# Clearing the semaphores of the first stages inside linear attention instead of behind a barrier after it

### Which function is being tuned?

```python
x = L0_attn_x
xn = _layernorm(x, axis=-1)
s = _L0_attn_ref(xn, ...)          # rotary, elu + 1, cumulative state over chunks of 64
g = _silu(_L0_ffn_ref(xn, ...))    # top 6 of 32 experts, and a shared expert
x = x + s * g
xn = _layernorm(x, axis=-1)
s = _L1_attn_ref(xn, ...)
g = _silu(_L1_ffn_ref(xn, ...))
x = x + s * g
return x
```

### What does the change do?

GpSimd clears the semaphores that the first normalisation, the routing and the experts took inside its program of linear attention, behind the first two fetches. The clearing of everything and the barrier after linear attention are gone. Semaphores that stages share, and those of linear attention itself, are no longer cleared or given back. The rarely taken branch for overfull experts clears its own, with a barrier, at its end.

```diff
@@ linear_attention, program of GpSimd
             pool.memset(v[:, :, :, P:W], 1.0).then_inc(ones_set, 1)
             fetch(0)
             fetch(1)
+            nc.clear_and_free_semaphores(m.past)
             pool.wait_ge(loaded, 16 * LOADS)
             sines(0)
             for j in range(NB):
@@ program
+                shared = len(taken)
                 layer_norm(nc, m, "ln0")
                 route_and_shared(nc, m)
                 experts(nc, m, "ex", range(E), False)
+                m.past = taken[shared:]
 
                 count = nc.values_load(m.more_count[0:1, 0:1])
                 with nc.If(count > 0):
+                    kept = len(taken)
                     experts(nc, m, "fx", range(E, NB_ALL), True)
                     combine_further(nc, m)
+                    nc.clear_and_free_semaphores(taken[kept:])
+                    nc.all_engine_barrier()
                 nc.end_ifs()
             linear_attention(nc, m)
 
-        nc.clear_and_free_semaphores(taken)
-        nc.all_engine_barrier()
```

### What did one profiled run look like?

The page is one execution under the profiler, slowest core; times in us unless marked ns, Lnnn a source line. Parts: engine busy times, 40 slices in busy tenths (PEclk is TensorE's granted clock), DMA queues, the critical chain, the costliest instruction groups (busy, mean ns, idle before and its releaser), DMA issues. The chain is left out here.

```text
span 721.1 us, 11535 instructions; the slowest of 8 cores (712.1 to 721.1 us)
## 1 busy us (share of the span) xinstructions
PE 570.5 (79%) x4397; PEld 355.6 (49%) x4397; DVE 506.6 (70%) x744; ACT 339.0 (47%) x446; POOL 295.8 (41%) x223
## 2 busy tenths in 40 slices
PE   0599889999999999945899888770690627869996
PEld 0477436777777777712455444440470314434443
DVE  5599873799987878712599788863897656867413
ACT  1543335889777767600345444452501311145772
POOL 0344272633465641016158999963348311100000
PEclk9879989999999999978899999965596677989998
DMA  8495064999999999349035554532961571010000
GB/s 238 154 280 193 2 187 119 302 298 329 315 321 317 328 322 335 125 102 265 3 113 179 160 159 154 161 127 55 318 240 39 77 82 27 1 62 2 3 2 31
DMA packets 47598, 117.66 MB, mean 163 GB/s; under 512 B 8219, under 2 KB 11931, under 8 KB 43152
## 3 DMA queue, kind: packets, MB, share of 16 engines
q1 hardware_dynamic: 38576, 91.21, 41.6%
q0 software_dynamic: 8960, 25.63, 11.7%
HBM read 99.56 MB, written 20.48 MB: 166 GB/s over the span
## 5 line engine op out<-in xcount | busy, mean ns | idle before, releaser
L661 POOL DMA_INDIRECT ex_xg<-rows_scratch,m_tokens x64 | 97.5, 1524 | 100.6 <-PE bank L812 78.5
L751 DVE SCALAR_TENSOR_TENSOR ex_wl<-m_ex_stage,ex_wh 128x2048 f16<-128x2048 f32 x32 | 73.5, 2296 | 20.6 <-ACT ex_wh L682 12.1
L62 PE MATMUL bank<-ex_xT,ex_wh 128*128 128x256 f16 x256 | 69.8, 273 | 0.0
L63 PE MATMUL bank<-ex_xT,ex_wl 128*128 128x256 f16 x256 | 69.8, 273 | 0.0
L61 PE MATMUL bank<-ex_xT,ex_wh 128*128 128x256 f16 x256 | 69.8, 273 | 0.0
L996 POOL DMA_INDIRECT la_parts<-y_scratch,m_slots x48 | 60.0, 1249 | 14.0 <-issue 13.3
L682 ACT ACTIVATE ex_wh<-m_ex_stage 128x2048 f16<-128x2048 f32 x32 | 60.9, 1902 | 4.1 <-PEq L230 4.1
L1658 DVE TENSOR_REDUCE m_mx<-bank 128x1 f32<-128x512 f32 (+2 forms) x96 | 48.1, 551 | 16.7 <-PE bank L1760 13.4
L61 PE MATMUL bank<-m_la_parts,m_xhl 128*128 128x512 f16 x96 | 38.4, 400 | 17.3 <-POOL la_v L1025 10.0
L1635 ACT ACTIVATE m_stage<-bank 128x1024 f32<-128x1024 f32 (+3 forms) x64 | 40.9, 649 | 22.1 <-PE bank L1779 14.8
L61 PE MATMUL bank<-ex_wh,ex_hh 128*128 128x512 f16 x128 | 48.5, 379 | 0.0
(11 more groups left out here) (285 smaller groups left out, 1543.5 us busy)
## 6 DMA issues: line engine op xcount, KB each, us to landing
m_ex_stage<-in_WE SPq DMA_DIRECT2D x34, 1024.0 KB
y_scratch<-ex_y SPq DMA_DIRECT2D x32, 512.0 KB
m_x<-in_x SPq DMA_DIRECT2D x16, 256.0 KB, 3.9
la_side<-in_w1T SPq DMA_DIRECT2D x8, 512.0 KB, 6.2
la_side<-in_w2T SPq DMA_DIRECT2D x8, 512.0 KB, 6.3
m_stage<-in_w1T SPq DMA_DIRECT2D x4, 1024.0 KB, 13.7
m_stage<-in_w2T SPq DMA_DIRECT2D x4, 1024.0 KB, 15.0
rows_scratch<-ln_xt SPq DMA_DIRECT2D x8, 256.0 KB, 2.2
```

Of the source, the lines that this page charges most:

```text
L62: pe.matmul(out, w_hi, x_lo, start=False, stop=False, **kw)
L63: return pe.matmul(out, w_lo, x_hi, start=False, stop=stop, **kw)
L661: pool.indirect_dma_start(xg[:, t % XR, :], None, m.rows_dram, bass.IndirectOffsetOnAxis(ap=m.tokens[:, at:at + 1], axis=0), **bound).then ...
L751: dve.scalar_tensor_tensor(wl[:, i % WR, :], stage[:, i % SR, :], WS, wh[:, i % WR, :], ALU.mult, ALU.subtract).then_inc(w_lo, 1)
```

### How long did it take before?

| | |
|---|---|
| median of 3 runs | 724.01 us (722.06 to 741.67) |
| profiled execution, time | 722.92 us |
| profiled execution, span of the slowest core (core 6) | 721.1 us |
| spans of the 8 cores | 712.1 to 721.1 us |
| PE / DVE / ACT / POOL busy | 79% / 70% / 47% / 41% |
| linear attention, first GpSimd instruction | 319.8 us |
| second normalisation, first instructions | 499.5 us |

### What was predicted before the run?

Nothing but waits was taken to bound the kernel where the change acts. The sum was 724.0 - 1.4 (removed drain, clear, barrier) + 4.5 (late sines) = 727.1 us; predicted 727 us, range 720.5 to 731.

### Did it help?

Faster: a run takes 0.57% less time than it did.

The change made the kernel faster by about half a per cent. The median of eight runs was 720.13 us (716.58 to 721.45), that of eight runs of the kernel before 724.53 us (722.06 to 745.93). The ratio to the kernel before is 0.9943, with a 95% interval from 0.9915 to 0.9971, so between 2.1 and 6.2 us less. Timed again in more rounds it was 0.9935 (0.9891 to 0.9979). Some executions of either kernel ran some per cent longer, with the cores of one die at a lower granted clock, and the ratios and mean spans of this text leave them out.

The account below looks back on a forecast made before the run.

Parts of the forecast that it names:

- strongest rival: GpSimd's new drain doesn't wait for the gathers' transfers, costs 0.3 us, the clear hides entirely: 722.6 us; no separate chance given.
- What the change takes away: Behind linear attention: second drain, 0.83 us clear and barrier, all engines idle, 1.4 us on the path removed.
- the length of the drain inside linear attention: Behind the first two fetches' gathers: drain and clear make the sines 3.2 to 9.1 us late, taken as 4.5 us.
- The free time of GpSimd: Between the last of the first twelve gathers and the sines, GpSimd has some 1.9 us free.
- the two rows of the kernel before: Drains following work of blocks with gathers, 5.3 and 11.2 us from their start, taken as measure for the new drain.
- the longer row: The 11.2 us drain stood in a stretch full of weight loads, so 4.5 us was chosen nearer the short one.

### Why was the prediction wrong?

It forecast 727 us, a loss of 3 us: 1.4 us taken away behind linear attention, and 4.5 us added inside it. The kernel gained 4.1 us (2.1 to 6.2). The way that the prediction named as its strongest rival, a drain that doesn't wait for the gathers' transfers, at 722.6 us, is the one that the chip took. The time came out lower still, at 720.1 us.

**What the change takes away was right.** The drain, clear and barrier behind linear attention were put at 1.4 us on the path. The gap there went from 1.56 to 0.12 us on every core, 1.44 us less.

**The step that failed is the length of the drain inside linear attention.** The prediction took two drains that end blocks with gathers (5.3 and 11.2 us) as the measure for the drain that comes with a clear, and put 4.5 us on the path. In fact it ended 0.17 us after the last gather on all eight cores, and the clear took 0.36 us. The two drains have one name in the trace and don't behave alike; what in the instruction makes the difference, the runs don't show. With a plain drain in the same place of the kernel before, and no clear there, the sines started 6.1 to 11.8 us behind the last gather and linear attention took 7.8 us more (171.1 to 178.9 us, mean of eight cores): the plain one waited until the gathers' data had landed, and 0.54 us more. So the delay that the prediction feared is real for a plain drain, and the clear's drain doesn't have it.

Nor were the two rows of the kernel before a measure of one wait. The 5.3 us were an addition of 1.26 us and 4.0 us that go with the number of gathers, though on core 1 the last of them had landed 17 us before the drain began. Of the 11.2 us, 2.0 were gathers still running or queued, 6.5 the wait for the last landing, and 2.7 came after it. The prediction laid the longer row to weight loads; nothing here shows that.

**The free time of GpSimd was read from one core.** The prediction gave GpSimd 1.9 us of free time ahead of the sines, its first work behind the gathers. That stood in the trace of the slowest core. On five of the eight cores of the kernel before, the sines start 0.02 to 0.03 us after the last gather, with no free time. Core 3 of the kernel before, and the same core with the change, where the sines come 0.72 us after the last gather:

```profile
328.75 0.95 POOL L996 DMA_INDIRECT la_parts<-y_scratch,m_slots  x1 [0.27 <-issue]
329.72 2.50 POOL L1006 TENSOR_TENSOR la_t<-la_a,la_sin 128x512 f32<-128x512 f32 x2
```

```profile
325.69 0.94 POOL L996 DMA_INDIRECT la_parts<-y_scratch,m_slots  x1 [0.27 <-issue]
327.35 3.19 POOL L1006 TENSOR_TENSOR la_t<-la_a,la_sin 128x512 f32<-128x512 f32 x2 [0.72 <-issue]
```

So drain and clear cost the sines 0.7 us there, and the clear doesn't hide entirely, as the rival had it. From GpSimd's first memset to the start of its last addition, linear attention took 0.5 us more in the middle core (170.85 to 171.32 us) and 0.9 us more in the mean of all. In a second profile of the changed kernel, in which two cores ran at a granted clock of 0.88, the middle core took 172.7 us; with the clear ahead of the gathers it took 170.4 us. The size of this cost is not settled.

**A second gain was missed.** The drain that ends linear attention became 0.97 us shorter (5.30 to 4.33 us), with all engines waiting for it. The prediction had no term for it. The length of that drain goes with the number of gathers since the drain before it. With the clear in each of these places, all eight cores showed:

| place of the clear | gathers between it and the last drain | last drain, us |
|---|---|---|
| ahead of the gathers | 48 | 5.31 |
| none inside (kernel before) | 48 | 5.30 |
| behind the first 12 (the change) | 36 | 4.33 |
| behind all 48 | 0 | 1.37 |

1.26 us of each is the addition ahead of it. Taking it off leaves (5.31 - 1.37) / 48 = 0.082 us for each gather, and the step from 48 to 36 gathers gives the same, (5.31 - 4.33) / 12. Drains that end blocks without gathers end 0.07 to 0.08 us behind the last operation. A gather ahead of the clear no longer counts at the last drain, and the clear's own drain doesn't take that time where it stands. A plain drain in that place shortened the last one to 4.31 us too, so a drain alone is enough for this; only the clear's does it without the wait.

**The main cause of the gain**, then, is the boundary behind linear attention, where all engines wait: 1.44 us of second drain, clear and barrier, and 0.97 us of the block's own drain, 2.4 us together on every core. The clear in its new place takes some of it back, 0.5 to 0.9 us by the first profile. Three other kernels bear the boundary out. The mean span of the eight cores fell by 2.1 us (standard error 0.4) with the clear ahead of the gathers, where the boundary is 1.44 us shorter, by 6.0 us (0.5) with the clear behind the last gather, where it is 5.4 us shorter, and by 1.2 us (0.4) with the clear inside linear attention and a clear and barrier put back behind it, where it is 1.15 us shorter.

The rest of the 4.1 us, some 2 us, is not settled and may be spread. In the first pair of profiles 0.8 us of the mean span are the output projection, which was short and at the higher mean clock on six cores of eight instead of one. But it doesn't go with the change: it was short on four cores in a second profile of the changed kernel, on three with the clear both inside and behind linear attention, on five with the clear behind the last gather, and on one with the clear ahead of the gathers, where its mean of 12.1 us was longer than the 11.7 us before. What decides when the clock falls wasn't tried.

### What carries over to other kernels?

In these runs a plain drain on GpSimd behind indirect DMAs waited for their data, and the drain at the end of the block took 0.08 us for each indirect DMA since the drain before it, with every engine waiting at the barrier behind it. A clear of finished semaphores right behind the last gather took that off for 0.7 us of GpSimd's time: here the last drain fell from 5.3 to 1.4 us. So before one instruction's length is taken for another's of the same name, ask what each row is made of and try it in the new place. And read free time on all cores, not on the slowest.

### What did the runs show of the hardware?

- A clear of semaphores takes longer with a larger range. By the semaphore events of the traces it was 0.13 us for 17 semaphores, 0.24 us for 37, 0.36 us for the 59 of the first stages and 0.83 us for the 146 of the first layer, which is 5.4 ns for each one more.
- The plain drain behind the experts' 64 gathers ended 8.7 to 10.7 us behind the last gather in the kernel before, and on all cores 2.66 us behind the last landing, against 0.54 us with twelve gathers: 0.04 us for each gather more, half of what each adds to a drain when all have long landed. It cost nothing there, since on core 6 the block's barrier came 30 us later, at 314.9.
- The Trainium skill, VectorE: DVE Perf Modes, section The DRAIN you can't avoid, speaks of drains of about 12 ns that the runtime puts on all five engines. The kernel's own drains in these traces are longer: on GpSimd from 0.04 us on an idle engine to 21.2 us behind gathers.
